# Running maxima of the latents' scores, and the softmax shifts of batches 1 to 3, moved from a preparation stage into the attention stage

## What was changed

The preparation stage keeps the maxima against the context of all batches, both latent steps and the shifts of batch 0, and the first latent step of batch 1. The other latent steps and the shifts of batches 1 to 3 go into the attention stage. There, near the end of each group of heads but those of the last batch, PE does one latent step into the banks T2, and DVE reduces it after its `split` of the latents and before the `sums` of T1; after g = 0 DVE also makes the shifts of the next batch. At the start of g = 1, PE transposes these shifts ahead of the latents' values. A step in the last of these groups is made for batch 0 again, and its result isn't used. The transfer of the feed-forward weights no longer waits until all the context has been normalised.

```diff
             sp.wait_ge(s["slab_free"], B + 2)       # SP: this wait went behind the two lines below
             sp.wait_ge(s["fill"], N_FILL)
             sp.dma_start(wide, w12).then_inc(s["w_in"], 16)
...
 # PE, preparation
-            for b in range(B):
-                maxima(b, b == 0, b == B - 1)
+            latent_step(0, 0, 4)
+            pe.wait_ge(s["hi"], N_FILL)
+            latent_step(0, 1, 6)
+            pe.wait_ge(s["l_max"], 1)
+            latent_step(1, 0, 4)
+            pe.wait_ge(s["lo"], N_FILL - 1)
+            turn_pairs(0)
+            turn_pairs(1)
+            pe.wait_ge(s["lo"], N_FILL)
+            pe.wait_ge(s["l_max"], 3)
+            maxima(0)
+            turn_pairs(2)
+            maxima(1)
+            turn_shifts(0, 3)
+            turn_pairs(3)
+            maxima(2)
+            maxima(3)
...
 # PE, attention, in batch(b, first, last), for each g
                     scores(b, g, [at(zcT, 0, off), at(zcT, 1, off)], 0, base + 1)
-                    if first and g == 0:
-                        turn_shifts(B - 1)
-
                     pe.wait_ge(s["t_lo"], 2 * (2 * b + g) + 1)
-                    values([at(zl, 0, b), at(zl, 1, b)], T2, base, True)
+                    if first and g == 0:
+
+                        pe.wait_ge(s["q_max"], 4 * (pairs_before(B - 1) + pairs(B - 1)) + 2)
+                    elif not last or g == 0:
+
+                        pe.wait_ge(s["l_max"], 2 * b + g + 3)
+                    pe.sem_inc(s["passed_pe"], 1)
+                    if g == 1 and not last:
+                        turn_shifts(b + 1, T2 + 1)
+                    values([at(zl, 0, b), at(zl, 1, b)], T2, base, True,
+                           b + 3 if g == 1 and not last else None)
                     if g == 1 or not first:
                         head_values(*group_before)
...
                         latent_scores(b + 1, 0, base + n + 1)
+                    if not last:
+
+                        pe.wait_ge(s["t_lo"], 2 * (2 * b + g) + 3)
+                        pe.sem_inc(s["passed_pe"], 1)
+                        latent_step(*((b + 1, 1) if g == 0 else (two_on(pe, b), 0)), T2)
                     if g == 1 or not first:
                         turn_heads(*group_before)
...
 # ACT, attention
                     exps(base + 1, mbias[:, bass.ds(NC * b, 1)])
-                    if first and g == 0:
-                        shifts(B - 1)
+                    if g == 1 and not last:
+                        shifts(b + 1, 5)
...
 # DVE, preparation
+            dve.wait_ge(s["mt_set"], 1)
+            latent_step(0, 0, 4, 0)
+            latent_step(0, 1, 6, 1)
+            latent_step(1, 0, 4, 2)
+            maxima(0)
+            batch_maxima(0, 1)
+            batch_shifts(0, 1)
+            for b in range(1, B):
+                maxima(b)
...
 # DVE, attention, in batch(b, first, last), for each g
                     sums(b, g, 1)
+                    if first and g == 0:
+                        batch_maxima(1, B)
...
+                    if not last:
+                        latent_step(*((b + 1, 1) if g == 0 else (two_on(dve, b), 0)), T2, 2 * b + g + 3)
+                        if g == 0:
+                            batch_shifts(b + 1, 2)
                     sums(b, g, 0)
```

More of the change, by code:

```diff
@@ L121, in perceiver_block @@
         mbias = reg[:, 6000:6000 + B * NC]
-        mt = [reg[:, c:c + (NP + 2) * H].rearrange("p (u h) -> p u h", h=H) for c in (8576, 8736)]
+        mt = reg[:, 8576:9216].rearrange("p (b u h) -> p b u h", b=B, h=H)
         rinv = sb("rinv", [128, HG], F32)
@@ L127, in perceiver_block @@
         wo_s = sb("wo_s", [128, NJ, D], F32)
-        c32 = reg[:, 8896:8896 + B * 2 * H].rearrange("p (b t h) -> p b t h", b=B, t=2)
+        c32 = reg[:, 5700:5700 + B * 2 * H].rearrange("p (b t h) -> p b t h", b=B, t=2)
         mall = sb("mall", [128, H], F32)
@@ L183, in perceiver_block @@
             const_done pool_fold fl_done cnt_done meta_done mb_done seq gt_done stat_ready rs_ready
-            lat_ready fill hi lo c_done c_used ctx_rs z_ready zT_fill zT_copied slab_free q_scores q_max
+            lat_ready fill hi lo c_done c_used ctx_rs z_ready zT_fill zT_copied slab_free q_scores q_max l_scores l_max mt_set b_max
             r_ready rT_done rT_copied row_set sc_ready exp_done p_ready pv_done t_hi t_lo u_done on_ready
@@ L207, in perceiver_block @@
         HEADS = (6, 6, 2, 4)
-        UB = 6
+        SC, T1, T2, UB = 0, 2, 4, 6
         block = ctx.enter_context(nc.Block())
@@ L219, in counts, with two_on @@
                     lambda b: nc.s_assert_within(eng.snap((off >> (b * 6 + 1)) & 31), 0, 3 * NP, skip_runtime_bounds_check_because="clamped when packed"))
+        def two_on(eng, b):
+            return nc.s_assert_within(eng.snap((b + 2) & (B - 1)), 0, B - 1, skip_runtime_bounds_check_because="masked")
         def prepared(e, part):
@@ L266, in _, with shift_rows @@
                                      .rearrange("a o k c d -> (a o k) c d")).then_inc(s[f"ctx_in{par}"], 16)
-            sp.wait_ge(s["slab_free"], B + 2)
             sp.wait_ge(s["fill"], N_FILL)
             sp.dma_start(wide, w12).then_inc(s["w_in"], 16)
-            for b in range(B):
+            def shift_rows(b):
                 sp.wait_ge(s["rT_copied"], b + 2)
@@ L276, in _ @@
                                  rT[H * k:H * k + H, :]).then_inc(s["row_set"], 16)
+            shift_rows(0)
+            sp.wait_ge(s["slab_free"], B + 2)
             sp.dma_start(rw_s, rw).then_inc(s["late_in"], 16)
@@ L283, in _ @@
             sp.dma_start(abr, abo.rearrange("(o d) -> o d", o=1).broadcast_to([128, 128])).then_inc(s["late_in"], 16)
+            for b in range(1, B):
+                shift_rows(b)
             sp.wait_ge(s["ready_out"], 1)
@@ L589, in turn_pairs, with turn_shifts @@
                     turn_pair(off + i)
-            def turn_shifts(b):
+            def turn_shifts(b, bank):
                 pe.wait_ge(s["r_ready"], b + 1)
@@ L596, in turn_shifts, with query, latent_step, maxima @@
                 pe.sem_inc(s["passed_pe"], 1)
-                pe.transpose(ps[0:64, 3, :].bitcast(F16)[:, 0:128],
+                pe.transpose(ps[0:64, bank, :].bitcast(F16)[:, 0:128],
                              rhl[:].rearrange("p a t h -> p (a t h)"), identh[:]).then_inc(s["rT_done"], 1)
-            def maxima(b, first, last):
-                n, off = pairs(b), pairs_before(b)
[L603 to L618, removed]
+            def query(b, h, t):
+                c = h * 128
+                return qq[:, 0, t, bass.ds(b, 1), c:c + 128].rearrange("p o n -> p (o n)")
+            def latent_step(b, k, bank):
+                keys = zlT[:, 0, bass.ds(b, 1), :].rearrange("p o d -> p (o d)")
+                for m in range(8):
+                    mm = pe.matmul(ps[:, bank + m // 4, m % 4 * 128:m % 4 * 128 + 128], query(b, 8 * k + m, 1), keys,
+                                   start=m % 4 == 0, stop=m % 4 == 3, skip_group_check=True)
+                mm.then_inc(s["l_scores"], 1)
+            def maxima(b):
+                n, off = pairs(b), pairs_before(b)
+                with pe.Fori(0, n) as i:
                     pe.wait_ge(s["zT_copied"], 2 * (off + i) + 4)
@@ L623, in pair @@
                     for k in range(4):
-                        pe.wait_ge(s["q_max"], base + 4 * i + k + 3)
+                        pe.wait_ge(s["q_max"], 4 * (off + i) + k + 1)
                         for j in range(2):
-                            bank = ps[:, 4 + 2 * (k % 2) + j, :]
+                            bank = ps[:, 4 + 2 * ((k + 1) % 2) + j, :]
                             for m in range(2):
-                                mm = pe.matmul(bank[:, m * 256:m * 256 + 256], query(4 * k + 2 * j + m, 0), keys,
+                                mm = pe.matmul(bank[:, m * 256:m * 256 + 256], query(b, 4 * k + 2 * j + m, 0), keys,
                                                start=m == 0, stop=m == 1, skip_group_check=True)
                         mm.then_inc(s["q_scores"], 1)
[L632 to L646, removed]
-            pe.wait_ge(s["lo"], N_FILL - 2)
-            for b in range(B):
-                maxima(b, b == 0, b == B - 1)
-            SC, T1, T2 = 0, 2, 4
+            pe.wait_ge(s["lo"], N_FILL - 2)
+            latent_step(0, 0, 4)
[15 more added lines that the diff above has]
+            maxima(3)
             def at(tile, hl, idx):
@@ L711, in latent_scores, with values @@
                 scores(b, g, [at(zlT, 0, b), at(zlT, 1, b)], 1, u)
-            def values(z, dst, u, alone):
+            def values(z, dst, u, alone, copied=None):
                 for k in range(2):
                     pe.wait_ge(s["p_ready"], 2 * u + k + 3)
+                    if k == 1 and copied is not None:
+                        pe.wait_ge(s["rT_copied"], copied)
                     d = ps[:, dst + k, :]
@@ L727, in batch @@
```

(64 more changed lines are left out.)

## The computation

```python
# x (4,128,128), ctx_1024 (4,2048,128), mask_BxS2_bk0 (4,2048)
xn = layer_norm(ctx, g1, b1); ln_lat = layer_norm(_layernorm(x), g2, b2)
q = ln_lat @ Wq                                              # 16 heads of 64
k, v = split(concatenate([xn, ln_lat], axis=1) @ Wkv)        # keys: context, then the 128 latents
weight = einsum('bhld,bhnd->bhln', q * scale, k * scale)
weight = where(mask on the context, weight, -max); weight = softmax(weight)
out = einsum('bhln,bhnd->bhld', weight, v) @ Wout
x = x + out
x = x + local_attention(_layernorm(x)); x = x + feed_forward(_layernorm(x))   # 8 experts, 2 chosen
```

## Baseline

| | us |
|---|---|
| median of 3 runs (lowest to highest) | 291.56 (290.2 to 291.65) |
| the profiled execution, its own time | 289.39 |
| span of the profiled execution | 287.5 |
| PE busy | 241.9 (84%) |
| DVE busy | 213.5 (74%) |
| ACT busy | 129.8 (45%) |
| POOL busy | 127.7 (44%) |
| mean granted TensorE clock | 0.891 |

### Profiler output for the unedited kernel

One profiled execution on the slowest core, in us unless ns is written; L12 is line 12 of the kernel. 1 busy time (PEld: TensorE's weight loads), 2 busy tenths in 40 slices (PEclk: granted clock), 3 DMA queues, 4 the chain that ended last, 5 costly groups with the idle time before them and its releaser, 6 DMA issues.

```text
span 287.5 us, 6874 instructions
## 1 busy us (share of the span) xinstructions
PE 241.9 (84%) x2119; PEld 133.2 (46%) x2119; DVE 213.5 (74%) x375; ACT 129.8 (45%) x210; POOL 127.7 (44%) x202
## 2 busy tenths in 40 slices
PE   2958996867777999999999999999888775499994
PEld 2733443434343335456455635455356654243553
DVE  5598999989998867665764666657586885668984
ACT  2465886002020365564645535544453566325540
POOL 3657777824990154533535355445600400104541
PEclk9999999555555699999999999999999999559999
DMA  5600010052000010000000000000000000000000
GB/s 161 206 1 21 18 36 2 1 183 121 0 4 1 2 39 13 1 3 2 0 0 0 0 0 2 0 0 2 0 1 3 5 2 2 0 0 2 0 3 36
DMA packets 5705, 6.31 MB, mean 22 GB/s; under 512 B 1584, under 2 KB 4784, under 8 KB 5552
## 3 DMA queue, kind: packets, MB, share of 16 engines
q1 hardware_dynamic: 5536, 5.98, 6.6%
q10 hardware_dynamic: 144, 0.00, 0.0%
HBM read 5.65 MB, written 0.26 MB: 21 GB/s over the span
## 4 chain that ended last, share of the span: by engine, by line
PE 47%; DVE 24%; issue 13%; ACT 6%; POOL 5%; DMA 2%; DVEq 1%; POOLq 0%; ACTq 0%; SPq 0%
PE ps L529 6%; PE ps L530 6%; PE ps L531 6%; PE ps L628 5%; DVE reg L1395 5%; POOL reg L426 4%; PE ps L675 3%; DVE reg L1424 3%; PE ps L717 3%; PE ps L719 3%; PE ps L718 3%; DVE reg L1430 2%; DVE zcT L1303 2%; PE ps L692 2%; PE ps L509 2%
## 5 line engine op out<-in xcount | busy, mean ns | idle before, releaser
L426 POOL CAST reg<-reg 128x512 f16<-128x512 f32 x64 | 50.5, 789 | 68.1 <-PE ps L719 53.1
L1424 DVE TENSOR_TENSOR reg<-reg 128x512 f16<-128x512 f32 x64 | 43.9, 694 | 35.0 <-POOL reg L426 35.0
L1052 ACT ACTIVATE reg<-ps,reg 128x512 f32<-128x512 f32 x48 | 31.6, 686 | 22.6 <-DVE reg L1424 16.9
L628 PE MATMUL ps<-zcT,qq 128*128 x96 | 24.3, 414 | 10.2 <-DVE reg L1395 5.1
L999 ACT ACTIVATE reg<-ps 128x512 f32<-128x512 f32 (+2 forms) x18 | 11.6, 665 | 42.2 <-PE ps L597 31.9
L1395 DVE TENSOR_REDUCE reg<-ps 128x1024 f32 x24 | 28.3, 1220 | 2.8 <-PE ps L628 2.1
L1057 ACT ACTIVATE reg<-ps 128x1024 f16<-128x1024 f32 x16 | 16.4, 1023 | 17.6 <-PE ps L675 15.0
L1430 DVE SCALAR_TENSOR_TENSOR reg<-ps,reg 128x1024 f16<-128x1024 f32 x16 | 19.5, 1220 | 5.9 <-ACT reg L1057 5.9
L999 ACT ACTIVATE qq<-ps 32x144 f32<-32x144 f32 (+7 forms) x38 | 15.2, 418 | 14.3 <-PE ps L767 3.7
L628 PEld LDWEIGHTS ps<-zcT,qq 128*128 128x128 f16 x96 | 10.9, 133 | 22.5 <-DVE reg L1395 11.6
L717 PE MATMUL ps<-reg,zc 128*128 128x512 f16 x48 | 18.3, 381 | 2.5 <-DVE reg L1424 2.2
(11 more groups left out here) (246 smaller groups left out, 543.3 us busy)
## 6 DMA issues: line engine op xcount, KB each, us to landing
reg<-in_L_ffn_w SPq DMA_DIRECT2D x1, 2112.0 KB, 8.2
raw<-in_ctx SPq DMA_DIRECT2D x6, 128.0 KB, 2.1
reg<-in_L_xattn_Wkv SPq DMA_DIRECT2D x2, 256.0 KB, 4.8
reg<-in_L_xattn_Wq SPq DMA_DIRECT2D x1, 512.0 KB, 6.1
reg<-in_L_xattn_Wkv SPq DMA_DIRECT2D x1, 512.0 KB, 7.0
wo_s<-in_L_xattn_Wout SPq DMA_DIRECT2D x1, 512.0 KB, 8.1
xs<-in_x SPq DMA_DIRECT2D x1, 256.0 KB, 5.1
qq<-reg SPq DMA_DIRECT2D x16, 4.0 KB, 1.8
```

The costliest lines, as they stand in the source:

```text
L426: pool.tensor_copy(ph[:, k, :], p32[:, k, :]).then_inc(s["p_hi"], 1)
L628: mm = pe.matmul(bank[:, m * 256:m * 256 + 256], query(4 * k + 2 * j + m, 0), keys, start=m == 0, stop=m == 1, skip_group_check=True)
L1052: act.activation(p32[:, k, :], ps[:, k, :], ACT.Exp, bias=bias, scale=XSCALE).then_inc(s["exp_done"], 1)
L1424: dve.tensor_tensor(pl[:, k, :], p32[:, k, :], ph[:, k, :], ALU.subtract).then_inc(s["p_ready"], 1)
```

## Forecast, written ahead of the run

DVE was taken to bound the preparation; PE, nearly full, and DVE's work at group ends the attention stage. -8.5 + 10.1 + 0.7 - 0.6 = +1.7 us gave 293.2 us, between 287.5 and 297.

## Measured

The edit cost 4.8% of the run time.

The changed kernel takes 304.74 us (median of 4 runs, 302.76 to 306.39) against 291.46 us of the kernel before beside it: ratio 1.048, 95% interval 1.044 to 1.052. The two profiled executions lie further apart than the medians: spans of 303.1 and 287.5 us.

A forecast was written before the change was run, and what follows sets the result against it.

The forecast's parts named there:

- DVE's order at the end of a group sets PE's pace: Attention stage, group ends: sums follow the last split at once and head values wait for them, so DVE's work there isn't free.
- Its terms of 1.2 and about 1.5 us: After g = 0: moved reduction 1.2 us, then shifts about 1.5; put at some 3.1 in batch 0, about 1.7 in batches 1 and 2.
- the reduction after the second group (g = 1) costs its length, 1.2 us: Attention stage, after each g = 1: the moved reduction stands before the sums and costs its whole length, 3 x 1.2 us.
- the delays are idle time alone: Attention stage: delays from moved reductions and shifts were summed to about 10.1 us, with no term for the clock.
- the attention stage starts some 8.5 us sooner: Preparation stage: DVE sets the pace with about 15.4 us in three gaps; some comes back, leaving some 8.5 us gained.
- about 2.4 had been allowed for each: Preparation: about 2.4 us for a third latent step with its wait, about 2.4 for DVE idle during PE's transposes before batch 2.
- the forecast of +1.7 us: Whole kernel: -8.5 + 10.1 + 0.7 - 0.6 = +1.7 us, so 293.2 us; chance of slower 0.43.
- 10.1, 0.7 and -0.6: Attention stage: 10.1 us for reductions and shifts, 0.7 for three batches' context maxima, -0.6 as batch 3's old shifts leave.
- a faster kernel could come of DVE and PE running ahead during the stalls: Strongest way to a faster kernel: running ahead makes up half the delays, sum -4 us, time 287.5; chance of faster 0.28.

## Looking back

### Why the kernel became slower, and where the prediction failed

**The main cause.** In the attention stage, DVE's reduction of each moved step stands behind the last split of the latents, ahead of what PE waits for: the reduction itself, which frees the banks of the latents' values, and after the first group of a batch (g = 0) also the shifts behind it. With the reduction put ahead of that split, and no other change, the kernel took 291.9 us in place of 304.74, as much as the kernel before (291.08 us beside it): the attention stage fell from 133.0 to 118.5 us, of 111.7 before the change. The earlier transfer of the feed-forward weights is in that kernel too, so it isn't the cause. The price of the place comes in two parts: PE idles at the end of six groups (14.0 us in waits of 1.9 to 3.4 us), and behind five of these waits TensorE is granted 1.2 GHz, not 2.4, for a few us. With the waits filled by products of zeros the clock stayed at its upper level, and the attention stage fell to 125.2 us: about 7.9 of the 21.4 us that it had grown by were clock. The rows say the same: the values and head values behind these five waits lasted about 7.7 us longer than at the upper level. (The whole kernel with filled waits took 300.29 us, 4.5 less than the changed one.)

**That DVE's order at the end of a group sets PE's pace: right.** The prediction had read it from the sums that follow the last split at once, and from the head values that wait for them. After g = 0, where DVE also makes the next batch's shifts, it had put the cost at 3.1 us in batch 0 and at about 1.7 in batches 1 and 2; PE's waits there were 3.40, 1.93 and 1.93 us. (Its terms of 1.2 and about 1.5 us make 2.7, not 3.1; where the rest comes from it doesn't say.)

**That the reduction after the second group (g = 1) costs its length, 1.2 us, by delaying the sums: too small, and by another wait.** The prediction counted only what the head values wait for, the sums, as if PE could do the latents' values while DVE reduces. The diff has a new wait for the reduction ahead of the latents' values, in either half, since the step writes to the banks in which the values are summed. So the values (six products, 1.3 us at the full clock) no longer overlap with DVE. PE waited 2.1 to 2.3 us there, three times. The sums were done at about 120.9 us, and the head values came only at 122.74, behind the values. From the head values of the first group to those of the second it is 10.7 us before the change (110.44 to 121.17) and 14.7 us after (108.08 to 122.74), clock included, 12.6 with PE kept busy (106.90 to 119.53), and 11.5 with the reduction ahead of the split (109.12 to 120.64).

**That the delays are idle time alone: the step that failed most.** The sum had no term for the clock, and about 7.9 us of the attention stage were clock. It costed PE's work behind a wait at the speed of the rows before, where TensorE ran at 2.4 GHz almost throughout (granted clock 0.99 in the attention stage). After the change it was 0.94, and the head values behind the first two of PE's new waits took 2.38 and 1.93 us, not 1.63. The Trainium skill, "TensorE: Matmul & The Clock Gate", Part 1, says that the throttled state is the default and that activity releases it, and under "HAM oscillation — how this bites in real kernels" that waits between bursts of products bring the lower clock back. The traces agree in direction: the clock fell behind five of six waits, and stayed up where the waits were filled, with products of zeros (granted clock 1.00); the waits in the page's example, for a DMA, are longer (some 3 to 5 us) than the 1.9 to 3.4 us here. The sum also had no term for PE's own part of the steps: PE was busy for 111.2 us of the attention stage with them (and the reduction ahead of the split), and for 108.8 us without them.

**That the attention stage starts some 8.5 us sooner: too much.** From DVE's first reduction the preparation is 6.0 us shorter in the profile after, at a granted clock of 0.70, and 4.5 to 4.8 us shorter, at 0.52 to 0.55, in those of the three kernels made from it (without the steps, with the reduction ahead of the split, with PE kept busy: 41.4 to 41.6 us against 46.15). The term that was mis-sized is PE's turning of context chunks: DVE waits 3.11 us for it before the first context maxima, and 3.20 us before those of batch 2, where about 2.4 had been allowed for each, in the first case with the third step's own 1.2: some 2.7 us too little. PE itself waits there for ACT's copies of the turned chunks (0.76 and 1.09 us ahead of the first scores), and in most of these profiles it is granted about half its clock in this stage (0.51 before the change); how much each of these costs was not separated.

**Of the forecast of +1.7 us against about +13** by the medians, or +15.6 in the two profiles: the preparation gave 6.0 us there, not 8.5; the attention stage grew by 21.4 us, where the terms for it (10.1, 0.7 and -0.6) make 10.2. Of the 11.2 us between, about 7.9 are clock, and the rest goes mainly to the waits after g = 1 (6.8 us for three, not 3.6) and PE's own steps. These parts overlap and do not add up exactly.

**That a faster kernel could come of DVE and PE running ahead during the stalls: not seen.** Idle time of PE in the attention stage went from 4.7 to 16.7 us; nothing made up for it. (Half of the delays, about 5 us, would also have made the sum -3.4, not -4.)

What was not split further is the 6.8 us by which the attention stage stays longer with the reduction ahead of the split: the shifts (PE still waits 2.0 us for them in batch 0, and its head values behind that wait take 1.93 us), the context's maxima of three batches in the first group, and the steps (1.5 us).

### What to carry to other kernels

Idle time of an engine, 26% for DVE in this case, says nothing of where work can be put: it must stand where the engine waits for another, not between the last input and the result for which the next engine waits. Here six steps with a reduction of 1.2 us each cost about 16 us, or 1.5 us with the reduction one step earlier in DVE's order (133.0 and 118.5 us of attention stage, 116.9 without them). Give a wait that a change puts on TensorE a second term, for the clock behind it (here about 1.6 us behind each of five waits of 1.9 to 3.4 us, and nothing behind a sixth), and read every wait that the diff adds for a buffer's sake: it takes an overlap away, not only time.

### What the runs showed of the hardware

Five of six waits of PE of 1.9 to 3.4 us, in a stage in which it had run at 2.4 GHz and nearly full, were followed by the lower clock: behind the wait of 2.33 us the six products of 512 columns started 0.43 us apart, and 0.215 us apart once more from 124.56 us on, some 4 us later. Behind one of two waits of 1.93 us the upper level held (head values in 1.62 us). Products of zeros, whose result changes nothing, kept the upper level: with 18 of them in each wait the granted clock of the stage was 1.00 in place of 0.94 and the stage 7.9 us shorter, although PE did more. The kernel became 4.5 us faster by them (300.29 against 304.74 us).
